# Copying a bank of y in two parts, and rounding the rows of two Winograd points from the copy

**Profiler page.** The page is one execution under the profiler, slowest core; times in us unless marked ns, Lnnn a source line. Parts: engine busy times, 40 slices in busy tenths (PEclk is TensorE's granted clock), DMA queues, the critical chain, the costliest instruction groups (busy, mean ns, idle before and its releaser), DMA issues.

```text
span 275.9 us, 3699 instructions; the slowest of 8 cores (274.9 to 275.9 us)
## 1 busy us (share of the span) xinstructions
PE 268.0 (97%) x1191; PEld 220.4 (80%) x1191; DVE 209.2 (76%) x351; ACT 176.0 (64%) x225; POOL 172.8 (63%) x152
## 2 busy tenths in 40 slices
PE   7999999999999999999999999999999999999993
PEld 6777778888788888888888888888888887777881
DVE  3778797978859758986898589587667795878883
ACT  2559677886767757785867577574456598423640
POOL 4774377899967965763776476656364289714423
PEclk9999999999999999999999999999999999999998
DMA  6770400062114205030511232050100000000026
GB/s 180 214 263 2 114 1 1 4 134 27 31 31 105 56 2 128 9 58 0 135 11 51 54 80 23 1 134 1 21 1 0 19 3 19 0 0 0 5 76 228
DMA packets 14723, 15.34 MB, mean 56 GB/s; under 512 B 8048, under 2 KB 8304, under 8 KB 14704
## 3 DMA queue, kind: packets, MB, share of 16 engines
q1 hardware_dynamic: 14560, 14.85, 22.1%
q10 hardware_dynamic: 144, 0.26, 0.3%
HBM read 7.41 MB, written 2.13 MB: 35 GB/s over the span
## 4 chain that ended last, share of the span: by engine, by line
PE 92%; DVE 4%; issue 1%; DMA 1%; ACT 0%; POOL 0%; DVEq 0%
PE st L938 10%; PE st L931 10%; PE ob L953 10%; PE ob L957 10%; PE ob L954 10%; PE ring L920 10%; PE ring L295 4%; PE ring L296 4%; PE ring L297 4%; PE st L999 3%; DVE nmax L1357 1%; DVE pl L1285 1%; PE st L295 1%; DMA qb<-nmax 1%; PE st L296 1%
## 5 line engine op out<-in xcount | busy, mean ns | idle before, releaser
L589 POOL TENSOR_TENSOR pl<-pf,ph 128x512 fp32r<-128x512 f32 x64 | 85.9, 1345 | 57.9 <-ACT ph L757 55.4
L1357 DVE TENSOR_REDUCE nmax<-ring 128x1 f32<-128x512 f32 x120 | 80.1, 683 | 21.0 <-PE ring L920 20.2
L757 ACT ACTIVATE ph<-st 128x1024 fp32r<-128x1024 f32 x64 | 65.7, 1026 | 32.7 <-PE ob L957 32.7
L754 ACT ACTIVATE pf<-st 128x1024 f32<-128x1024 f32 x64 | 65.8, 1028 | 19.7 <-PE st L938 12.2
L1285 DVE TENSOR_TENSOR pl<-pf,ph 128x512 fp32r<-128x512 f32 x64 | 64.4, 1007 | 1.6 <-ACT ph L757 0.9
L938 PE MATMUL st<-qb,kb 65*128 65x512 f32 x128 | 51.0, 398 | 0.1
L931 PE MATMUL st<-qa,ka 128*128 128x512 f32 x128 | 51.1, 399 | 0.0
L957 PE MATMUL ob<-pl,v 128*128 128x512 f32 x128 | 50.5, 395 | 0.2 <-DVE pl L1285 0.2
L953 PE MATMUL ob<-ph,v 128*128 128x512 f32 x128 | 50.6, 395 | 0.0
L954 PE MATMUL ob<-ph,v 128*128 128x512 f32 x128 | 50.2, 392 | 0.0
L920 PE MATMUL ring<-ka,qa 128*128 128x512 f32 x120 | 47.9, 402 | 0.2 <-DVE nmax L1357 0.2
(11 more groups left out here) (265 smaller groups left out, 386.0 us busy)
## 6 DMA issues: line engine op xcount, KB each, us to landing
qa<-qs SPq DMA_DIRECT2D x28, 128.0 KB, 2.9
qb<-qs SPq DMA_DIRECT2D x14, 128.0 KB, 2.5
rbc<-bounce SPq DMA_DIRECT2D x14, 128.0 KB, 3.2
out<-x SPq DMA_DIRECT2D x7, 256.0 KB, 2.8
x<-x SPq DMA_DIRECT2D x3, 512.0 KB, 7.1
wo_raw<-out_w SPq DMA_DIRECT2D x4, 256.0 KB, 4.6
wo_raw<-query_w SPq DMA_DIRECT2D x1, 768.0 KB, 4.5
core_raw<-core_w SPq DMA_DIRECT2D x1, 576.0 KB, 6.0
```

The lines of the kernel that those rows point to most:

```text
L589: pool.tensor_tensor(pl[:, g % 2, cols], pf[:, g % 2, cols], ph[:, g % 2, cols].bitcast(F32), ALU.subtract).then_inc(low_pool, 1)
L754: act.activation(pf[:, g % 2, :], scores, ACT.Exp).then_inc(exp_full, 1)
L757: act.activation(ph[:, g % 2, :], scores, ACT.Exp).then_inc(exp_hi, 1)
L1357: dve.tensor_reduce(nmax2[:, t, j:j + 1], ring_bank(item), AX.X, ALU.max, negate=True).then_inc(max_read, 1)
```

**Old kernel.**

| what | value |
|---|---|
| time, median of 3 runs | 278.34 us (278.26 to 278.4) |
| the profiled execution's own time | 277.61 us |
| its span, slowest core (core 7) | 275.9 us |
| spans of the eight cores | 274.9 to 275.9 us |
| granted TensorE clock, mean by core | 0.995 to 1.000 |
| PE busy | 268.0 us (97%) |
| DVE (VectorE) busy | 209.2 us (76%) |
| ACT (ScalarE) busy | 176.0 us (64%) |
| POOL (GpSimd) busy | 172.8 us (63%) |
| the chain that ended last, by engine | PE 92%, DVE 4%, issue 1%, DMA 1% |

**Reference program.**

```python
# x: (8, 512, 32, 32); per image
x = x + attention(_gn(x))                      # 8 heads of 64, one key and one value for all heads
# second layer: group norm, then a 3x3 convolution whose weight is factored
weight = jnp.einsum('pqhw,op,qi->oihw', core_tensor, last_factor, first_factor)
out = lax.conv_general_dilated(_gn(x), weight, (1, 1), ((1, 1), (1, 1)))
x = x + out + bias[None, :, None, None]
```

**Modification.** ScalarE copies the bank of the first half in two instructions instead of one: the even rows first, then, when VectorE has made the rounded point 1 (`t_first` at 1), the odd rows. VectorE makes the rounded point 1 when the even rows are there, reading the odd rows from the bank as before. It then makes the rounded point 2 itself, once the odd rows are copied too; ScalarE no longer rounds that point. All that VectorE makes of the first half after point 1 (rounded point 2, and the full points 2 and 1) it makes from the two sets of copied rows in SBUF; before, one operand was the bank in PSUM. The bank of the second half is copied in one instruction, as before, and comes after the odd rows.

```diff
-    HIGH_BY_ACT = [(0, 2), (0, 0), (0, 3), (1, 0), (1, 3), (1, 1), (1, 2)]
+    HIGH_FROM_BANK = [(0, 1), (0, 2)]
+    HIGH_BY_ACT = [(0, 0), (0, 3), (1, 0), (1, 3), (1, 1), (1, 2)]
...
-                hi(y_rows[:, 1 + ROWS * j:1 + ROWS * (j + 1), :], as_rows(y_bank[j]), y_kept)
+                if j == 0:
+                    hi(kept_rows(0, 1), as_rows(y_bank[0])[:, 0::2, :], even_rows_kept)
+                    act.wait_ge(t_first, 1)
+                    hi(kept_rows(0, 2), odd_rows(0), y_kept)
+                else:
+                    hi(y_rows[:, 1 + ROWS:1 + 2 * ROWS, :], as_rows(y_bank[1]), y_kept)
...
             def high_convolution(j, i):
-                if (j, i) == (0, 1):
-                    pe.wait_ge(t_first, 1)
+                if (j, i) in HIGH_FROM_BANK:
+                    pe.wait_ge(t_first, HIGH_FROM_BANK.index((j, i)) + 1)
...
+            def t_kept_rows(dst, i, s):
+                dve.tensor_tensor(dst, kept_rows(0, 2), kept_rows(0, 1), ALU.add if i == 1 else ALU.subtract
+                                  ).then_inc(s, 1)
+
             def t_complete(n):
                 j, i = FULL_BY_DVE[n]
-                dve.wait_ge(y_kept, j + 1)
-                t_from_rows(t_full[:, i, row_pairs(j), :], j, i, t_dve)
+                if j == 0:
+                    t_kept_rows(t_full[:, i, row_pairs(0), :], i, t_dve)
+                else:
+                    dve.wait_ge(y_kept, 2)
+                    t_from_rows(t_full[:, i, row_pairs(j), :], j, i, t_dve)
...
-            dve.wait_ge(y_kept, 1)
             dve.wait_ge(columns_zeroed, 2)
-            dve.wait_ge(n2.low_pool, CT - 1)
+            dve.wait_ge(even_rows_kept, 1)
             t_from_rows(inside(th, 0, 1), 0, 1, t_first)
+            dve.wait_ge(y_kept, 1)
+            t_kept_rows(inside(th, 0, 2), 2, t_first)
+            dve.wait_ge(n2.low_pool, CT - 1)
             t_complete(0)
             t_complete(1)
```

More of the change, by code:

```diff
@@ L221, in build_program @@
         rows_zeroed, columns_zeroed = sem("rows_zeroed"), sem("columns_zeroed")
-        y_made, y_kept = sem("y_made"), sem("y_kept")
+        y_made, even_rows_kept, y_kept = sem("y_made"), sem("even_rows_kept"), sem("y_kept")
         t_first, t_dve, t_pool, t_hi, t_lo = (sem(n) for n in ("t_first", "t_dve", "t_pool", "t_hi", "t_lo"))
@@ L1543, in t_low @@
                     dve.wait_ge(t_pool, FULL_BY_POOL.index((j, i)) + 1)
-                if (j, i) == (0, 1):
-                    dve.wait_ge(t_first, 1)
+                if (j, i) in HIGH_FROM_BANK:
+                    dve.wait_ge(t_first, HIGH_FROM_BANK.index((j, i)) + 1)
                 else:
@@ L1570, in add_result @@
                 dve.scalar_tensor_tensor(tile, bank, bias_col[:, c:c + 1], tile, ALU.add, ALU.add).then_inc(last_done, 1)
+            dve.wait_ge(columns_zeroed, 2)
+            dve.wait_ge(even_rows_kept, 1)
+            t_from_rows(inside(th, 0, 1), 0, 1, t_first)
             dve.wait_ge(y_kept, 1)
-            dve.wait_ge(columns_zeroed, 2)
+            t_kept_rows(inside(th, 0, 2), 2, t_first)
             dve.wait_ge(n2.low_pool, CT - 1)
-            t_from_rows(inside(th, 0, 1), 0, 1, t_first)
             t_complete(0)
```

**Outcome.** The edit cost 0.58% of the run time.

The changed kernel takes 279.41 us (median of 5 runs, 279.08 to 280.24) against 278.26 us for the kernel before in the same session: ratio 1.0058, 95% interval 1.0044 to 1.0071 (the quotient of the two medians is 1.0041). It is slower by about half a per cent.

A forecast was written before the change was run, and what follows sets the result against it. The prediction took TensorE to bound the kernel; 1.4 us of VectorE delay less 0.3 us of slack left the second half some 1.1 us late, swallowing the 0.25 us early start. It forecast 279.4 us, range 278.3 to 280.1.

The forecast's parts named there:

- the first convolution matmul 0.25 us forward: First half's start: copying 256 columns instead of 512 takes about 0.36 us, so this matmul starts some 0.25 us earlier.
- free for the second half's sums 1.4 us later: VectorE's queue after the first half: free near 261.0 us instead of 259.6, a delay of 1.4 us.
- Four SBUF-only instructions beside GpSimd at 0.82 us and three at 0.42: VectorE's three sums and four low parts from 256.4 us: about four slowed by GpSimd, three not, 4.6 us together.
- The mean of 755 ns: Average read from the earlier profile for VectorE's SBUF-only subtractions beside GpSimd; sums from the bank took 413 ns.
- the later odd rows: ScalarE's second copy waits for VectorE's 0.42 us sum: rows near 256.4 instead of 255.75 us, GpSimd about 0.65 us later.
- the slower sums: VectorE makes three sums from two SBUF operands beside GpSimd, instead of two with a PSUM operand.
- about 0.3 us to spare: Rounded point 1 of the second half: ended at 260.46, taken at 260.87 us; this slack leaves that half 1.1 us late.
- TensorE's own chain: Behind the second half's late start nearly all was taken as TensorE's chain, with the half some 1.1 us late.
- A wait of 0.2 us for the rounding of point 2: First half: this rounding, slowed by GpSimd, may make a wait of 0.2 us, hidden by the second half's delay.

**Why the prediction was right, and the steps that missed.**

The main cause of the slower time: a VectorE instruction with both operands in SBUF takes about twice as long while GpSimd's subtractions run, and the change turned two sums of the VectorE queue that TensorE waits for into such instructions and put a pause ahead of them. In the changed kernel the two full sums of the first half (the unrounded points 2 and 1) take 954 ns each. With GpSimd's four subtractions cut to 2 of 32 columns, and all else as in the change, they take 432 ns, and the last matmul of the kernel starts 15.31 us after the start of ScalarE's first copy of y instead of 16.95 (15.52 before the change). Such times are counted from that start, as medians of the eight cores.

- The copy in two parts was to bring the first convolution matmul 0.25 us forward. The direction was right, the size too large: 0.14 us. The copy of the even rows takes 0.38 us, as supposed (0.36), against 0.60 for the whole bank, but VectorE started 0.10 us after its end, where it had started 0.03 us after the whole copy's end. This is not due to the two parts: with one copy of the bank and the changed order of VectorE's waits the matmul comes at 1.27 us (1.20 before, 1.06 in the changed kernel). So the shorter copy gave 0.21 us, and 0.07 us were lost with the order of the waits.
- VectorE was to be free for the second half's sums 1.4 us later: 1.41 us was measured. That this fits so closely is in part luck. Four SBUF-only instructions beside GpSimd at 0.82 us and three at 0.42 were forecast; that is 4.54 us, and was written as 4.6. Measured were four that started 0.77 to 0.98 us apart, 0.88 on average, and three at 0.33 to 0.34, in all 4.53 us (257.33 to 261.86 on the slowest core). Slow ones came out too cheap by 0.24 us in all, quick ones too dear by 0.25. The mean of 755 ns that the prediction read for low parts beside GpSimd mixes three beside it (0.70, 0.95 and 0.96 us) with one after its end (0.41).
- The delay has two halves of like size. With the full sums made from the bank again the last matmul came 0.54 us earlier, with one copy of the bank again 0.55 us earlier, and with both undone, so that only VectorE's rounding of point 2 was left, 1.26 us of the 1.43 were gone. The prediction named both, the later odd rows and the slower sums. VectorE's pause until the odd rows are copied is still there in the run in which GpSimd has little to do, and TensorE loses nothing there: the pause costs where slowed work follows it.
- TensorE was to have about 0.3 us to spare, so that the second half would start 1.1 us late: 1.06 us. The prediction's sum rests on one wait, for the rounded point 1 of the second half. TensorE had three: 0.27 us for point 0 of the first half, which comes late from GpSimd, 0.39 us for the first half's low part of point 2, and then 0.25 us for that one. As it comes last, it alone sets the second half's start, and the sum was right without the others.
- The step that failed: nearly all behind that matmul was taken for TensorE's own chain, so that the loss would stay near 1.1 us. The slack was paid back 3 us later. VectorE's low part of the convolution's result stands at the end of the same queue, and TensorE takes it as it comes, in both kernels: 8.39 us after the start of ScalarE's first copy before the change, 9.80 us with it. So all 1.41 us of VectorE's delay reached TensorE, and the last matmul was 1.43 us late. By that step the forecast of 279.4 us should have been some 0.3 us higher. That the median was 279.41 us all the same is luck: the ratio's interval (1.2 to 2.0 us more than before) holds both sums.
- A wait of 0.2 us for the rounding of point 2 was thought possible. It didn't come: that sum began 0.11 us before GpSimd and took 425 ns. With one copy of the bank GpSimd was already at work when it began, and it took 706 ns.

The Trainium skill, "SBUF — State Buffer", section "Who interferes with whom", states that a VectorE instruction with two SBUF inputs contends with a GpSimd instruction that reads SBUF, and that one with at most one SBUF input, outside the 2-port performance modes, does not. The traces agree: 954 ns beside GpSimd's whole subtractions and 432 beside those cut to 2 of 32 columns for the first kind, and 415 ns beside GpSimd for a sum with an operand in the bank.

**What to carry to other kernels.**

An operand that is still in PSUM was no disadvantage for VectorE while GpSimd was at work (415 ns, against 954 with both operands in SBUF): price a sum by where both operands lie and by who works beside it, not by its shape. When one engine's queue feeds the critical engine twice, slack at the first place saves nothing if the second has none; look for the last wait that the queue ends. And an extra hand-off that makes one start earlier puts off all that stands behind it, here VectorE's next instruction by 0.53 us: price both.

**What the runs showed of the hardware.**

- Making one VectorE instruction faster slowed the next ones, since more of them then stood beside GpSimd: in the changed kernel with the full sums made from the bank again, these took about 0.41 us instead of 0.95 and the four low parts 796 ns on average instead of 658. The gain from curing two instructions (0.54 us each by their durations) was halved by this.
- GpSimd is slowed as well, from 782 ns on average for one of its subtractions, where VectorE, after one copy of the bank, rounds point 2 and makes its full sums from the bank, to 915 ns in the changed kernel; by their starts, from 0.68 to 0.70 us apart to 0.87 or 0.88.
- Three waits stand ahead of VectorE's first sum in the kernel before, that for the copy first. In the changed kernel one of them is moved behind the sum and that for the copy comes last; so it does in two kernels with one whole copy. All three started the sum 0.10 us after the copy's end, on all cores, and the kernel before 0.03 us after it. The traces show where it goes: with the copy's wait last, an instruction of 0.02 us in VectorE's queue, which does nothing but wait, starts 0.04 us after the copy's end, and the sum 0.07 us after that; in the kernel before, VectorE's queue has no instruction between the copy's end and the sum.
